# Two buffers for a pair's sums in a neighbour maximum, and an attention limit made on ScalarE under a named table set

## The edit

In the neighbour maximum `sums` gets two buffers, used in turn also for turning a quad's merged maximum. PSUM for them comes from `tally`, now half a tile at a time and copied by ACT to SBUF (`take_tally`), and from `first_ps`, now half a pair. Firsts and sums go in halves, in another order among the steps. The rows in need are asked for at step 2, not 0. In layer 1 the limit is made by ACT alone from prepared columns `qz`, and table sets are loaded by name in all attention layers; `turn_limits` moves from step 60 to 56.

```diff
-COUNT_AT = {2: (0, 1), 3: (2,), 4: (3,), 5: (4,), 6: (5,), 7: (6, 7)}
+COUNT_AT = {2: (0, 1), 3: (2,), 4: (3,), 6: (4, 5), 7: (6, 7)}
+HALVES = 2
+NEED_AT = 2
+TOP_AT = 2
+PAIRS = T // 2
...
-THETA_AT = 60
+THETA_AT = 56
...
+LN_EXP = "natural_log_exp_and_others"
+STEPS_SET = "sigmoid_and_others"
...
-        tally = ctx.enter_context(nc.psum_tensor("tally", [P, T, COLS], F32))
-        first_ps = ctx.enter_context(nc.psum_tensor("first_ps", [P, 2, CI], F32))
-        sums = ctx.enter_context(nc.psum_tensor("sums", [P, 2, CI], F32))
...
+        tally = ctx.enter_context(nc.psum_tensor("tally", [P, T // HALVES, COLS], F32))
+        first_ps = ctx.enter_context(nc.psum_tensor("first_ps", [P, CI], F32))
+        sums = ctx.enter_context(nc.psum_tensor("sums", [P, 2, 2, CI], F32))
...
+            def lone_half(p, a):
+
+                act.wait_ge(first_made, 2 * p + a + 1)
+                nc.scalar.activation(lone[:, p % 2, a, :], first_ps[:, :], ACT.Relu, saturate=False).then_inc(lone_made, 1)
+
+            def take_tally(t, h):
+
+                act.wait_ge(counted, HALVES * t + h + 1)
+                if t > 0:
+                    act.wait_ge(codes_used, t)
+                g = T // HALVES
+                words = codes[:, :].rearrange("p (g w) -> p g w", w=WPG)
+                nc.scalar.activation(words[:, h * g:(h + 1) * g, :], tally[:, :, 0:WPG], ACT.Copy).then_inc(tally_out, 1)
+                nc.scalar.activation(extra_words[:, h * g:(h + 1) * g, :], tally[:, :, WPG:COLS], ACT.Copy).then_inc(tally_out, 1)
 
             def phase(t, q, k, turn=True, needs=True, pairs=None, quad=None):
 
                 for e in range(8):
+                    paired = pairs is not None and e + 1 in pairs[1]
+                    if paired:
+                        lone_half(pairs[0] + e + 1, 0)
+                    if e == 0 and 0 < t <= T:
+                        take_tally(t - 1, 1)
...
+                    if paired:
+                        lone_half(pairs[0] + e + 1, 1)
+                    if e == NEED_AT and needs:
                         hold(act, need_summed, t - 1)
...
+            def first_half(p, q, n, a):
+
+                if 2 * p + a > 0:
+                    pe.wait_ge(lone_made, 2 * p + a)
+                nc.tensor.matmul(first_ps[:, :], firsts[:, :], stage[:, q, 2 * n + a, :], start=True, stop=True).then_inc(first_made, 1)
+
+            def sum_half(quad, n, a):
+
+                p, at = quad * PAIRS + n, pair_at(quad, n)
+                pe.wait_ge(lone_made, 2 * p + a + 1)
+                if a == 0:
+                    pe.wait_ge(sums_used, at + 1)
+                for part_ in range(3):
+                    last = nc.tensor.matmul(sums[:, at % 2, a, :], xs[:, part_, 2 * n + a, :], lone[:, p % 2, a, :], start=(part_ == 0), stop=(part_ == 2))
+                if a == 1:
+                    last.then_inc(sums_ready, 1)
...
 # PE, each step e of a tile, in the new order
+                    if ahead is not None:
+                        first_half(*ahead, 0)
                     if turns:
...
                         turn(t, e)
...
+                        sum_half(quad, n, 0)
+                    if ahead is not None:
+                        first_half(*ahead, 1)
+                    if e == NEED_AT and needs:
+                        rows_in_need(t - 2, k, t * 8 + NEED_AT + 2 if turns else T * 8 + 2)
...
+                    if turns and e in COUNT_AT:
...
+                    if quad is not None:
+                        sum_half(quad, n, 1)
+                        if n == TOP_AT - 1 and tops:
+                            turn_top(quad - 1)
...
 # layer 1, ACT
             def limits(c, b, expo_of=None):
 
+                nc.scalar.preload_act_table_set(STEPS_SET)
                 for j in range(T):
...
                 nc.scalar.activation(den7[:, :], banks[4][:, :], ACT.Copy).then_inc(den_sb, 1)
+                nc.scalar.preload_act_table_set(LN_EXP)
...
-                hold(act, chain, c * CHAIN + 2)
-                nc.scalar.activation(logs[:, :], den[:, :], ACT.Ln, scale=THR, bias=tiny[:, 0:1]).then_inc(ln_done, 1)
-                hold(act, chain, c * CHAIN + 5)
-                nc.scalar.activation(limit[:, :], over[:, :], ACT.Exp, scale=0.8).then_inc(limit_made, 1)
...
+                nc.scalar.activation(bsum[:, :], den3[:, :, 0], ACT.Copy, scale=THR, bias=TINY).then_inc(bsum_made, 1)
+                hold(act, bsum_made, c + 1)
+                for k in range(TC):
+                    nc.scalar.activation(logs[:, k:k + 1], den3[:, k, 1:2], ACT.Ln, bias=bsum[:, k:k + 1], scale=rowq[:, k, 0:1]).then_inc(ln_done, 1)
+                hold(act, ln_done, (c + 1) * TC)
+                for k in range(TC):
+                    nc.scalar.activation(over[:, k:k + 1], logs[:, k:k + 1], ACT.Relu, bias=rowq[:, k, 1:2], scale=-4.0).then_inc(over_made, 1)
+                nc.scalar.activation(part8[:, :], logs[:, :], ACT.Copy, scale=0.8).then_inc(over_made, 1)
+                hold(act, over_made, (c + 1) * (TC + 1))
+                for k in range(TC):
+                    nc.scalar.activation(limit[:, k:k + 1], over[:, k:k + 1], ACT.Exp, bias=part8[:, k:k + 1], scale=-0.8).then_inc(limit_made, 1)
...
 # layers 2 and 3, ACT
+                nc.scalar.preload_act_table_set(LN_EXP)
                 chunks(act, chunk, end)
```

More of the change, by code:

```diff
@@ L51 @@
 SPREAD_AT = 51
-THETA_AT = 60
+THETA_AT = 56
 RATIO_AT = 8
-CHAIN = 5
+CHAIN = 2
+LN_EXP = "natural_log_exp_and_others"
+STEPS_SET = "sigmoid_and_others"
 WR = 8
@@ L204, in neighbour_max @@
         counted = sem("counted")
-        cnt_used = sem("cnt_used")
+        tally_out = sem("tally_out")
+        codes_used = sem("codes_used")
         first_made = sem("first_made")
@@ L233, in neighbour_max, with pair_at, top_at @@
         nm_done = sem("nm_done")
+        def pair_at(quad, n):
+            return quad * PAIRS + n + (quad if n >= TOP_AT else max(quad - 1, 0))
+        def top_at(quad):
+            return (quad + 1) * PAIRS + quad + (TOP_AT if quad < NC - 1 else 0)
         block = ctx.enter_context(nc.Block())
@@ L347, in phase @@
                                              tp[e % 2][:, :, :].bitcast(U16), ACT.Sign, saturate=False).then_inc(evacuated, 1)
-                    if e == 0 and needs:
+                    if paired:
+                        lone_half(pairs[0] + e + 1, 1)
+                    if e == NEED_AT and needs:
                         hold(act, need_summed, t - 1)
                         nc.scalar.activation(need_i[0:1, k % 2, :], need_ps, ACT.Copy).then_inc(need_in, 1)
-                    if pairs is not None and e + 1 in pairs[1]:
-                        lone_pair(pairs[0] + e + 1, (e + 1) % 2)
+                    if e == 5 and turn:
+                        take_tally(t, 0)
                     if e in STORE_AT and t >= TC:
@@ L389, in turn, with rows_in_need @@
                 last.then_inc(transposed, 1)
-            def rows_in_need(s, k, turns):
-                hold(pe, evacuated, (s + 2) * 8 + 2 if turns else T * 8 + 2)
+            def rows_in_need(s, k, turned):
+                hold(pe, evacuated, turned)
                 hold(pe, need_made, s + 1)
@@ L399, in count @@
                 for g in range(e * TRB, (e + 1) * TRB):
-                    last = nc.tensor.matmul(tally[:, g, :], stage[:, q, g, k * P:(k + 1) * P], powers[:, :], start=True, stop=True)
+                    last = nc.tensor.matmul(tally[:, g % (T // HALVES), :], stage[:, q, g, k * P:(k + 1) * P], powers[:, :], start=True, stop=True)
                 return last
[L403 to L416, removed]
-                last.then_inc(sums_ready, 1)
[L419 to L424, removed]
+            def first_half(p, q, n, a):
+                if 2 * p + a > 0:
+                    pe.wait_ge(lone_made, 2 * p + a)
+                nc.tensor.matmul(first_ps[:, :], firsts[:, :], stage[:, q, 2 * n + a, :], start=True, stop=True).then_inc(first_made, 1)
@@ L426, in phase, with turn_top @@
+            def turn_top(quad):
+                at = top_at(quad)
+                pe.wait_ge(top_merged, quad + 1)
+                pe.wait_ge(sums_used, at + 1)
+                for k in range(TC):
+                    last = nc.tensor.transpose(sums[:, at % 2, 0, k * P:(k + 1) * P], merged[:, k * P:(k + 1) * P], ident[:, :])
+                last.then_inc(sums_ready, 1)
             def phase(t, q, k, turns=True, needs=True, quad=None, tops=True):
                 for e in range(8):
+                    n = 8 * k + e
+                    p = None if quad is None else quad * PAIRS + n
+                    ahead = None
+                    if quad is not None and n + 1 < PAIRS:
+                        ahead = (p + 1, 1 - q, n + 1)
+                    elif quad is not None and turns:
+                        ahead = (p + 1, q, 0)
+                    if ahead is not None:
+                        first_half(*ahead, 0)
@@ L429, in phase @@
                     if turns:
```

(93 more changed lines are left out.)

13 lines of the change are left out of this document (4 added, 9 removed).

## The program it belongs to

```python
# layer 0, for each row of adj
vals = jnp.max(jnp.where(mrows[:, :, None], X[None, :, :], neg), axis=1)
# layer 1
e = leaky_relu((h @ a_src)[:, None] + (h @ a_dst)[None, :], 0.2)
valid = (adj > 0) & (h.sum(axis=1) != 0)[None, :]
att = jnp.where(valid, softmax(jnp.where(valid, e, NEG), axis=1), 0.0)
L = valid.sum(axis=1)
attention = jnp.where(att >= 1e-4, att, 0.0) * L[:, None]
attention = jnp.where((att.max(axis=1) > 1e-4)[:, None], attention, 0.0)
out = elu(h + attention @ h)
# after every layer
x = layernorm(x + out)
```

## The kernel as it stood

| | us |
|---|---|
| median of the timed runs | 6350.86 |
| the profiled execution's own time | 6353.27 |
| its span | 6351.7 |
| PE busy | 5288.5 (83%) |
| DVE busy | 4781.5 (75%) |
| ACT busy | 2056.1 (32%) |
| GpSimd (POOL) busy | 1192.9 (19%) |

### One profiled run, no edit

One profiled execution on the slowest core, in us unless ns is written; L12 is line 12 of the kernel. 1 busy time (PEld: TensorE's weight loads), 2 busy tenths in 40 slices (PEclk: granted clock), 3 DMA queues, 4 the chain that ended last, 5 costly groups with the idle time before them and its releaser, 6 DMA issues. The chain is left out here.

```text
span 6351.7 us, 93723 instructions
## 1 busy us (share of the span) xinstructions
PE 5288.5 (83%) x24260; PEld 2433.7 (38%) x24370; DVE 4781.5 (75%) x8747; ACT 2056.1 (32%) x2685; POOL 1192.9 (19%) x1398
## 2 busy tenths in 40 slices
PE   2666767777677655999999999988999998999999
PEld 1333333333333313333333333325444445444444
DVE  4676766667677664888888888887888886888887
ACT  1444444444444423444444444421010111010110
POOL 2545444444454520000000000000000000000000
PEclk8888988888888886999999999997999998999999
DMA  5777777777777721011111111002221211212210
GB/s 191 183 182 188 187 180 182 186 184 186 181 185 185 170 70 54 34 41 41 41 35 41 41 41 41 28 1 88 76 69 67 73 53 61 77 63 78 85 59 31
DMA packets 150568, 628.52 MB, mean 99 GB/s; under 512 B 30368, under 2 KB 39008, under 8 KB 92688
## 3 DMA queue, kind: packets, MB, share of 16 engines
q1 hardware_dynamic: 78464, 482.61, 21.5%
q0 software_dynamic: 34768, 73.21, 11.4%
q10 hardware_dynamic: 36864, 67.13, 3.0%
HBM read 551.49 MB, written 75.53 MB: 99 GB/s over the span
## 5 line engine op out<-in xcount | busy, mean ns | idle before, releaser
L1201 PE MATMUL bank<-w,GX 128*128 128x512 f32 x6144 | 2831.1, 607 | 24.4 <-DVE w L1416 18.1
L1201 PEld LDWEIGHTS bank<-w,GX 128*128 128x128 f32 x6144 | 1130.2, 191 | 1389.4 <-issue 1382.4
L1430 DVE SCALAR_TENSOR_TENSOR w<-q,E,m 128x512 f32<-128x512 f32 x2048 | 1449.2, 749 | 274.7 <-PE bank L1201 183.2
L281 POOL DMA_INDIRECT ring<-x_ext,idx x1051 | 1025.5, 976 | 1181.6 <-DVE X L517 359.3
L505 DVE TENSOR_TENSOR top<-top,sums 128x1024 f32<-128x1024 f32 x496 | 604.3, 1218 | 642.1 <-remote 381.5
L416 PE MATMUL sums<-lone,xs 128*128 128x512 fp8e4 x3072 | 864.7, 424 | 250.9 <-DVE top L505 141.4
L346 ACT ACTIVATE stage<-tp 128x1024 fp8e4<-128x1024 uint16 x512 | 523.5, 1025 | 1205.1 <-PE tp L388 582.5
L1416 DVE SCALAR_TENSOR_TENSOR w<-q,E,u 128x512 f32<-128x512 f32 x1024 | 762.8, 746 | 172.7 <-PE bank L1201 172.0
L1405 DVE SCALAR_TENSOR_TENSOR u<-theta,E,m 128x512 fp8e4<-128x512 f32 x1024 | 767.1, 750 | 132.3 <-issue 72.0
L1264 ACT ACTIVATE above<-bank,offset 128x512 fp8e4<-128x512 f32 x1024 | 648.0, 684 | 630.8 <-PE bank L1129 628.9
L416 PEld LDWEIGHTS sums<-lone,xs 128*128 128x128 bf16 x3072 | 301.1, 106 | 792.3 <-issue 574.2
(11 more groups left out here) (229 smaller groups left out, 3348.1 us busy)
## 6 DMA issues: line engine op xcount, KB each, us to landing
adjb<-in_adj SPq DMA_DIRECT2D x256, 1024.0 KB
m<-mask_t SPq DMA_DIRECT2D x192, 1024.0 KB, 5.0
mask_t<-stage ACTq DMA_DIRECT2D x256, 256.0 KB
ring<-x_ext,idx POOLq DMA_INDIRECT x1051
out<-X SPq DMA_DIRECT2D x16, 256.0 KB, 2.5
nhc<-nhd POOLq DMA_DIRECT2D x32, 2.0 KB, 1.8
Wn<-in_L_gnn_W SPq DMA_DIRECT2D x3, 64.0 KB
A<-in_L_gnn_a SPq DMA_DIRECT2D x6, 0.5 KB
```

The source lines that it names most:

```text
L281: pool.indirect_dma_start(ring[:, s, :], None, x_ext, bass.IndirectOffsetOnAxis(ap=idx[:, k, s:s + 1], axis=0)).then_inc(done, 16)
L1201: last = nc.tensor.matmul(acc[b][:, :], GX[:, j, :], w[:, j % WR, :], start=(j == 0), stop=(j == T - 1))
L1430: nc.vector.scalar_tensor_tensor(out=w[:, j % WR, :], in0=q, scalar=E[:, j:j + 1], in1=m[:, b, j, :], op0=ALU.max, op1=ALU.mult).then_inc( ...
```

## Measured

The edit cost 3.6% of the run time.

The changed kernel takes 6580.9 us against 6350.0 us (medians of 8 executions each), 1.036 times as long (95% interval 1.0345 to 1.0375). The profiled execution has a span of 6577.3 us, 225.6 us more than the 6351.7 us before.

A forecast was written before the change was run, and what follows sets the result against it. It took hand-overs between in-order engines to bound the neighbour maximum's tiles, and the PE to bound layer 1. 6351 - 160 (second sums buffer) - 48 (layer 1) gave near 6145 us, range 6000 to 6310.

The forecast's parts named there:

- The two buffers for the pair sums: Neighbour maximum: the PE runs one pair ahead, DVE one behind; 2.5 of DVE's 3.4 us a tile gained, 160 us.
- It has the room: Neighbour maximum: ACT, busy 143.9 of 320 us, can take about four short copies a tile and two half evacuations per whole.
- The idle time with no releaser on these engines: Neighbour maximum: DVE's further 225.5 us before the maximum, 6.1 us a tile, were expected to stay.
- The way to slower: Neighbour maximum: one PSUM bank for firsts makes each half wait for ACT; 3 us more a tile, near 6495 us; chance 0.08.
- Layer 1: Attention limit chain without GpSimd step or table load between steps: 3 of 5 idle PE us a chunk gained, 48 us.
- the two reloads of sigmoid's table set in a chunk: Layer 1: the two reloads of 1.28 us around a chunk's sigmoids become one, part of the 48 us.
- Layers 2 and 3: The layers after layer 1: should not move.

## Looking back

### Why the prediction was wrong

The main cause: the PSUM for the second sums buffer was paid for with closer hand-overs between the PE and ACT, and in this kernel the PE's answers often reach ACT and DVE late while GpSimd's gathers run: 287 of 469 of its semaphore updates in bursts of gathers (less than 1 us apart) came over 1 us after the recorded end of the work, 3 of 648 outside them. The second buffer alone gained 2.5% (159 us); the rest of the change lost 6.1%; together 3.6% slower, 6581 instead of 6350 us. With the gathers left out of both kernels, the same change made the kernel 139 us faster (5601 against 5740 us).

Step by step:

- The two buffers for the pair sums. The prediction took 2.5 us a tile, 160 us, as gained. With the second buffer alone taken away from the changed kernel it took 1.0611 instead of 1.036 times the time of before: 159 us. The mechanism was right; that the sizes agree is in part luck. The 159 us were measured in the new order, where with one buffer the PE stood 223.6 us for DVE in 1280 us, against 65.0 us in the kernel before; and from the kernel before to the changed one DVE's wait for the sums fell by 1.1 us a tile (3.4 to 2.3), not by 2.5.
- "It has the room": ACT's extra work was judged by its busy time, 143.9 of 320 us. This is the step that failed, together with the next one. ACT had the room (15.7 us of a tile before, 17.6 of 39.1 us after), but the PE stood 419 us in 1280 us ahead of the firsts where it had stood 77 us. By these runs it counts how often, and how soon in its order, the PE comes back for ACT's answer. Going from the kernel before to the changed one, the runs give this ledger: counts copied by ACT in halves and the rows in need asked for later +1.3% (with layer 1's gain in it), a pair's firsts in halves +1.9%, one bank for these halves, made on either side of the turn, +2.1%, the sums split around the other steps +0.9%, the second sums buffer -2.5%. The sizes hold in this order only: the firsts in halves alone, in the kernel before and with the PE still waiting for both at once, cost 0.2%, and a second bank alone, in the changed order with one sums buffer, gained nothing (6749.0 against 6742.1 us).
- The idle time with no releaser on these engines, 6.1 us a tile ahead of DVE's maximum. It was expected to stay, a fixed cost. It grew to 12.1 us (396.8 us over 32.75 tiles), and all such waits of ACT and DVE from 15.8 to 26.3 us a tile. It is gone, in both kernels, when the gathers are left out. The prediction took a wait that it could not explain as a constant, and the change multiplied the places where it can strike: the PE gives 35 semaphore updates a tile, where it gave 26. Their number alone costs nothing: with 8 more a tile, for which nobody waits, the kernel before took 1.0013 times its time. A count of the trace shows where the time goes: the gather bursts fill 19.8 us of a tile before and 20.1 us after. A tile has eight steps, each with one evacuation of turned blocks. One that begins within a burst takes 5.34 us before and 8.42 us after, one that begins outside them 3.4 us in both. Some 1.3 steps fewer begin in a tile's bursts (3.70 and 2.38), and 1.3 steps at 3.4 us, with bursts 0.3 us longer, are the 4.7 us that a tile lost.
- The way to slower. It named the one bank for the firsts and ACT's stalls, 3 us more a tile and 6495 us, with a chance of 0.08. The place was right: ahead of the firsts the PE now stands longest, and a tile lost 4.7 us. But the bank, with the halves on either side of the turn, is only one of the terms, 2.1%, and not the whole loss.
- Layer 1, where ACT alone makes the limit of the attention values. The prediction took 3 us of a chunk's 5 idle us, 48 us in all. From the first to the last cut layer 1 is 39.1 us shorter, and a chunk takes 106.2 instead of 109.2 us, measured from the first weighted term of chunk 1 to that of chunk 15. One part of the reasoning missed: the two reloads of sigmoid's table set in a chunk were to become one, but both are there still, since the Exp of the layer's output falls between the sigmoids (L1264 is that Exp, L1309 the sigmoid). What went is one load of the limit's chain, and the other (L1312) no longer waits for GpSimd. The chain's two loads before the change, from 2600 to 3880 us:

```profile
L1271 ACT ACT_TABLE_LOAD x12 | 15.4, 1283 | 18.5 <-POOL den L1055 18.5
L1273 ACT ACT_TABLE_LOAD x12 | 15.4, 1283 | 42.3 <-POOL over L1059 42.3
```

  The table loads and the limit's turn, after it, from 2860 to 4140 us:

```profile
L1312 ACT ACT_TABLE_LOAD x12 | 15.4, 1283 | 0.2
L1301 ACT ACT_TABLE_LOAD x12 | 15.4, 1283 | 0.2
...
L1264 ACT ACT_TABLE_LOAD x11 | 14.1, 1283 | 0.2
L1309 ACT ACT_TABLE_LOAD x11 | 14.1, 1283 | 0.2
...
L1211 PE MATMUL bank<-ident,limit 128*128 128x128 f32 x48 | 7.4, 278 | 0.7
```

  The PE's wait for the limit fell from 16.5 us to 0.7 us, and no wait of DVE for theta is left (44.6 us before; all its idle time ahead of `u` fell from 60.3 to 37.2 us). The Trainium skill ("ScalarE: Activation LUTs", section "Table sets: the hidden batching unit") says that one set holds both exp and ln, so that a chain of the two needs one load; this trace agrees, with one load of 1283 ns for the chain where there were two.
- Layers 2 and 3 were not to move, and did not: 2077.6 and 2076.5 us from layer 1's last cut to the end.

What stays open: why the PE's answers come late while gathers run (GpSimd's issuing or the gathers' traffic; the runs took both away together), whether the PE itself stands then, how the 2.1% divide between the single bank and the halves around the turn, and which of the halved counts with ACT's copies and the later request costs the 1.3%.

### What to carry to other kernels

Before a buffer is bought with another engine's buffer, count the places where an engine waits for an answer to what it has just issued, and how much of its own work lies between; spare time of the other engine does not pay for a shorter loop (here ACT was busy under half the time, and the PE's idle time ahead of the firsts grew from 77 to 419 us in 1280 us). Idle time that a profile cannot put down to an engine of the core is not a constant (here it grew from 15.8 to 26.3 us a tile): find out with one run what it goes with, here by leaving the gathers out, before a change adds waits that it can strike. Where one part of a change gains and another loses, run the parts alone; the second buffer gained 159 us, in a form that lost more elsewhere.

### What the runs showed of the hardware that was not expected

While GpSimd's indirect DMAs run, work that the PE's records show as done reaches other engines late: 287 of 469 of its semaphore updates in bursts over 1 us, against 3 of 648 outside them. At the place shown, ACT and DVE wait for different results of the PE that are 4.2 and 4.4 us late, and go on within 0.03 us of each other. Without those DMAs none of 1707 updates is over 1 us late, and the PE's granted clock in the neighbour maximum is 0.98 to 0.99 instead of 0.81 to 0.86. One semaphore update more from the PE for each pair, for which nobody waits, leaves the time where it was (1.0013, 0.9999 to 1.0027).
